# One-hots from unshifted ids, compared with 8 r + c of each partition, in a DLRM tower

## The edit

The ids stay as they were loaded. A tile of 128 x 8 holds 8 r + c in partition r, column c, and compare c takes column c as its scalar, where it took the constant c. ScalarE's shifts leave its order, with their semaphore; VectorE waits for the ids' DMA itself.

```diff
@@ START, SLOT1, SLOT: the steps i and j are gone @@
-START = ("i0 s0 s1 i1 s2 l0 s3 l1 r0 i2 s4 l2 s5 l3 r1 s6 l4 s7 l5 r2 s8 l6 s9 l7 r3 j0 l8 j1 l9 r4 f "
-         "n0 r5 n1 n2 r6 n3 n4 r7 j2 r8")
+START = ("s0 s1 s2 l0 s3 l1 r0 s4 l2 s5 l3 r1 s6 l4 s7 l5 r2 s8 l6 s9 l7 r3 l8 l9 r4 f "
+         "n0 r5 n1 n2 r6 n3 n4 r7 r8")
...
-        row_i = sb("row_i", [P, 1], i32)
-        row_f = sb("row_f", [P, 1], fp32)
+        row_i = sb("row_i", [P, RPP], i32)
+        row_f = sb("row_f", [P, RPP], fp32)
...
-            nc.gpsimd.iota(row_i[:], [[1, 1]], base=0, channel_multiplier=-RPP)
+            nc.gpsimd.iota(row_i[:], [[1, RPP]], base=0, channel_multiplier=RPP)
...
-            def shift_ids(h, par, j):
-
-                a, b = IDS[par][j]
-                if isinstance(h, int) and h == 0 and par == 0 and j == 0:
-                    act.wait_ge(row_f_made, 1)
-                act.wait_ge(ids_loaded[j], DMA * (chunk(h, par) + 1))
-                nc.scalar.activation(ids_bc[:, a:b, :], ids_bc[:, a:b, :], ACT.Identity,
-                                     bias=row_f[:, 0:1]).then_inc(ids_shifted, 1)
-
...
-                    dve.wait_ge(ids_shifted, chunk(h, par) * len(IDS[0]) + starts.index(u) + 1)
+                    dve.wait_ge(ids_loaded[starts.index(u)], DMA * (chunk(h, par) + 1))
...
                 for c in range(RPP):
                     last = nc.vector.tensor_scalar(onehot[0:TP, lookup_place(u), c, :],
-                                                   ids_bc[0:TP, u, :], float(c), None, ALU.is_equal)
+                                                   ids_bc[0:TP, u, :], row_f[0:TP, c:c + 1], None, ALU.is_equal)
...
+            dve.wait_ge(row_f_made, 1)
             for u in range(LOOKUPS[0]):
```

More of the change, by code:

```diff
@@ L52 @@
 LAYER2, LAYER3 = 4, 5
-START = ("i0 s0 s1 i1 s2 l0 s3 l1 r0 i2 s4 l2 s5 l3 r1 s6 l4 s7 l5 r2 s8 l6 s9 l7 r3 j0 l8 j1 l9 r4 f "
-         "n0 r5 n1 n2 r6 n3 n4 r7 j2 r8")
-SLOT1 = "d0 j0 d1 l5 d2 d3 r0 l6 d4 d5 l7 d6 d7 r1 j1 l8 r2 f n0 n1 r3 n2 r4 n3 r5 n4 r6 r7 j2 r8"
-SLOT = ["m0 j0 m1 r0 m2 m3 r1 m4 d0 d1 m5 d2 d3 l5 r2 d4 d5 l6 d6 d7 l7 r3 j1 l8 l9 r4 f n0 n1 r5 n2 r6 n3 j2 r7 n4 r8",
-        "m0 j0 m1 r0 m2 m3 r1 m4 d0 d1 m5 d2 d3 l5 r2 d4 d5 l6 d6 d7 l7 r3 j1 l8 r4 f n0 n1 r5 n2 r6 n3 j2 r7 n4 r8"]
+START = ("s0 s1 s2 l0 s3 l1 r0 s4 l2 s5 l3 r1 s6 l4 s7 l5 r2 s8 l6 s9 l7 r3 l8 l9 r4 f "
+         "n0 r5 n1 n2 r6 n3 n4 r7 r8")
+SLOT1 = "d0 d1 l5 d2 d3 r0 l6 d4 d5 l7 d6 d7 r1 l8 r2 f n0 n1 r3 n2 r4 n3 r5 n4 r6 r7 r8"
+SLOT = ["m0 m1 r0 m2 m3 r1 m4 d0 d1 m5 d2 d3 l5 r2 d4 d5 l6 d6 d7 l7 r3 l8 l9 r4 f n0 n1 r5 n2 r6 n3 r7 n4 r8",
+        "m0 m1 r0 m2 m3 r1 m4 d0 d1 m5 d2 d3 l5 r2 d4 d5 l6 d6 d7 l7 r3 l8 r4 f n0 n1 r5 n2 r6 n3 r7 n4 r8"]
 SLOT_LAST = "m0 m1 r0 m2 m3 r1 m4 d0 d1 m5 d2 d3 l5 r2 d4 d5 l6 d6 d7 l7 r3 l8 r4 f r5 r6 r7 r8"
@@ L188, in dlrm_tower @@
         iotas_made = sem("iotas_made")
-        ids_shifted = sem("ids_shifted")
         row_f_made = sem("row_f_made")
@@ L463, in run @@
                 for kind, x in steps(order):
[L464 to L467, removed]
                     if kind == "d":
```

## What the kernel has to compute

```python
e = jnp.stack([tbl_0[ids[:, 0]], ..., tbl_25[ids[:, 25]]], axis=1)      # (2048, 26, 128)
sd = jnp.einsum('bfd,bd->bf', e, dense)
ss = jnp.einsum('bfd,bgd->bfg', e, e)
iu, ju = jnp.triu_indices(26, k=1)
z = jnp.concatenate([dense, sd, ss[:, iu, ju]], axis=1)
h = jnp.concatenate([z, dense], axis=1)                                 # (2048, 607)
h = jnp.maximum(h @ W_top1 + b_top1, 0.0)                               # 512
h = jnp.maximum(h @ W_top2 + b_top2, 0.0)                               # 256
return h @ W_top3                                                       # (2048, 1)
```

## Baseline

| | |
|---|---|
| median of 3 runs | 566.14 us (565.67 to 573.84) |
| the profiled execution, its own time | 558.6 us |
| its span | 556.8 us |
| TensorE busy (weight loads) | 401.6 us (361.3 us) |
| VectorE busy | 186.7 us |
| ScalarE busy | 211.6 us |
| GpSimd busy | 258.0 us |
| mean granted TensorE clock | 0.859 |

### One profiled run, no edit

The page is one execution under the profiler, slowest core; times in us unless marked ns, Lnnn a source line. Parts: engine busy times, 40 slices in busy tenths (PEclk is TensorE's granted clock), DMA queues, the critical chain, the costliest instruction groups (busy, mean ns, idle before and its releaser), DMA issues.

```text
span 556.8 us, 9727 instructions
## 1 busy us (share of the span) xinstructions
PE 401.6 (72%) x3976; PEld 361.3 (65%) x3976; DVE 186.7 (34%) x684; ACT 211.6 (38%) x312; POOL 258.0 (46%) x270
## 2 busy tenths in 40 slices
PE   2603957777449869787849895688749887597898
PEld 2602856677338858577737895487747876496776
DVE  3503934263201544034420462124520355132300
ACT  3402733344313343334333352335334344255422
POOL 6774866336752266614664256524665256300000
PEclk9955896888778898879888997789888898799699
DMA  7951133325210152102511053102521042102030
GB/s 184 249 136 52 44 82 102 109 55 150 60 38 25 36 143 69 46 13 64 149 47 39 21 132 88 40 25 47 146 69 38 21 107 86 29 3 66 25 87 2
DMA packets 44509, 40.70 MB, mean 73 GB/s; under 512 B 29943, under 2 KB 36335, under 8 KB 44464
## 3 DMA queue, kind: packets, MB, share of 16 engines
q1 hardware_dynamic: 36016, 22.75, 15.8%
q0 software_dynamic: 8448, 17.32, 12.0%
HBM read 34.29 MB, written 5.76 MB: 72 GB/s over the span
## 4 chain that ended last, share of the span: by engine, by line
PE 53%; another core or an unknown queue 15%; issue 14%; ACT 8%; DVE 6%; DMA 2%; SPq 1%; DVEq 0%; ACTq 0%
PE oh_ps L590 23%; PE dot_ps L609 14%; PE mlp_ps L634 7%; DVE onehot L518 5%; PE mlp_ps L645 4%; PE tr_ps L575 4%; ACT feat L418 3%; ACT feat L423 2%; PE mlp_ps L653 1%; ACT ids_bc L407 1%; DMA dots<-tbl_dram 1%; DVE table_lo L505 1%; DMA dots_scratch<-rows 1%; ACT h L438 1%
## 5 line engine op out<-in xcount | busy, mean ns | idle before, releaser
L382 POOL DMA_INDIRECT rows<-tbl_dram,idx_sb x264 | 257.5, 975 | 220.8 <-PE tr_ps L575 101.2
L518 DVE TENSOR_SCALAR onehot<-ids_bc 125x256 fp32r<-125x256 int16 x608 | 137.9, 298 | 159.6 <-issue 53.6
L590 PE MATMUL oh_ps<-onehot,table_hi 125*128 125x256 f32 x608 | 106.8, 324 | 63.6 <-issue 30.8
L590 PEld LDWEIGHTS oh_ps<-onehot,table_hi 125*128 125x128 f32 x608 | 90.8, 220 | 70.8 <-issue 37.5
L423 ACT ACTIVATE feat<-oh_ps 128x256 f32<-128x256 f32 x76 | 51.8, 690 | 157.9 <-remote 66.5
L590 PE MATMUL oh_ps<-onehot,table_lo 125*128 125x256 f32 x608 | 96.2, 305 | 2.3 <-issue 2.1
L609 PE MATMUL dot_ps<-feat 128*54 128x52 f32 x2048 | 77.1, 235 | 23.2 <-issue 21.4
L590 PEld LDWEIGHTS oh_ps<-onehot,table_lo 125*128 125x128 f32 x608 | 88.6, 214 | 3.5 <-issue 3.1
L609 PEld LDWEIGHTS dot_ps<-feat 128*54 128x54 f32 x2048 | 69.6, 150 | 31.8 <-issue 27.6
L418 ACT ACTIVATE feat<-tr_ps 128x512 f32<-128x512 f32 (+1 forms) x72 | 82.5, 1146 | 15.4 <-remote 9.3
L527 DVE COPY dots<-dot_ps 54x416 f32<-54x416 f32 x56 | 32.2, 593 | 161.4 <-remote 123.4
(11 more groups left out here) (26 smaller groups left out, 72.6 us busy)
## 6 DMA issues: line engine op xcount, KB each, us to landing
dots_scratch<-dots SPq DMA_DIRECT2D x28, 175.5 KB
rows<-tbl_dram,idx_sb POOLq DMA_INDIRECT x264
ids_bc<-ids_t_dram SPq DMA_DIRECT2D x12, 256.0 KB
feat<-tbl_dram SPq DMA_DIRECT2D x6, 480.0 KB
zt<-dots_scratch SPq DMA_DIRECT2D x14, 117.0 KB
dots<-tbl_dram SPq DMA_DIRECT2D x3, 480.0 KB
ids_bc<-ids_t_dram SPq DMA_DIRECT2D x4, 320.0 KB
dense_sb<-dense_f_dram SPq DMA_DIRECT2D x8, 128.0 KB
```

What stands on the lines that cost most here:

```text
L382: nc.gpsimd.indirect_dma_start(rows[:, g, t, :], None, tables[UNIT[par][u][k]], bass.IndirectOffsetOnAxis(ap=idx_sb[:, par, g * TILES + t: ...
L518: last = nc.vector.tensor_scalar(onehot[0:TP, lookup_place(u), c, :], ids_bc[0:TP, u, :], float(c), None, ALU.is_equal)
L590: last = nc.tensor.matmul(lookup_psum(u), part[0:TP, u, c * D:(c + 1) * D], onehot[0:TP, lookup_place(u), c, :], start=(part is table_hi a ...
```

## A guess before measuring

The prediction took a relay between TensorE, VectorE and ScalarE to bound the kernel at slot level. It summed 566.1 - 5.6 (shifts on the chain) - 0.5 (start) + 1 (column operand) = 561 us, between 553 and 569.

## Measured

Slower: a run takes 1.2% more time than it did.

The change makes the kernel slower: the ratio of the times after to those before is 1.0121, with a 95% interval of 1.0077 to 1.0166. The medians of 19 runs each are 572.43 us after and 568.26 us before.

What follows compares the result with a forecast made beforehand.

Steps and rivals of the forecast that it cites:

- I expect the same rate with perhaps 5 to 10 ns more each: VectorE's 608 one-hot compares: a column scalar keeps the constant's rate and adds perhaps 5 to 10 ns to each.
- the term of 1 us: Cost of the column operand on the chain: some 15 groups of eight compares, each compare slightly longer, about 1 us.
- 15 groups: VectorE's one-hots on the chain that ended last: 5% of it, 28 us or some 15 groups of eight compares.
- The rival: Column operand slows VectorE's compares some 130 ns each, 16 us over 15 groups: 576 us or more; slower by over 2%: 0.07.
- The gain from the shifts: 24 shifts leave ScalarE, 22.6 us busy, mostly waiting time; 5.6 us on the chain and 0.5 us more come off.
- the chain's pieces: ScalarE's shifts of the ids on the chain that ended last: 1%, 5.6 of 556.8 us, to be saved.
- 0.5 us for the start: At the start, first one-hots gain about 1 us without the shift; table loads take most back; 0.5 us counted.
- The copy behind a shift: On ScalarE, the copy of transposed rows behind a 1.07 us shift comes earlier by that shift.

## Review

### Why the prediction was wrong

**The main cause.** What made the kernel slower is the scalar operand of the compares. Read from a column of the partition, it adds a fixed 60 ns to each, and VectorE's group of eight grew from 1.82 to 2.39 us (medians of all 76 groups, from the start of the first compare to the end of the last), which makes it longer than the lookup of some 2.0 us that it feeds. With this operand alone, and ScalarE's shifts left in, the kernel was 1.91% slower than before (0.6 to 3.2%; by the medians of all runs 0.7%). With the shifts gone, the kernel took 572.43 us with the column and 561.12 us with the constant. The whole change is 1.21% slower (0.77 to 1.66%). Whether the column does harm in another way than by the length of the group is not shown: six small compares in its place, ahead of each group, made the kernel 2.8% slower (0.6 to 5.0%), but GpSimd's gathers and the clock changed with them.

**The step that failed: "I expect the same rate with perhaps 5 to 10 ns more each".** The forecast took the compare with a column operand to cost nearly what it costs with a constant. The rate did stay, 0.52 ns an element with either. But each compare took 60 ns more, six to twelve times what was allowed for: 286 ns against 347 ns at 256 elements, measured side by side in a run that adds compares at the kernel's very end, when the other engines are done. In the sum the term of 1 us should have been 15 groups x 0.57 us = 9 us, and the sum 566.1 - 5.6 - 0.5 + 9 = 569 us, no gain but a loss. The trace of the kernel before has no compare with a column, so nothing in it priced the operand, and the forecast put a number there without a row. The Trainium skill ("DVE: scalar operands, raw-bit mode, write accounting and state across instructions", section 1, Scalar operands) says of a scalar read through a pointer, one value per partition, that a "bf16 scale or an int32 index then needs no cast beforehand and does not take up the second tensor stream". The scalar here is fp32, and the equal rates agree with that sentence; what cost the time was the fixed part.

**The rival was of the right kind and the wrong mechanism.** It had the column make the compares slow by losing the rate, some 130 ns each at 256 elements, and a time of 576 us. The loss is half of that and does not grow with size: 60 ns at 128 elements, 61 at 256, 60 at 1024.

**The groups on the path.** The forecast counted 15 groups of eight on the chain, and took that number as given. It rose: with the column alone one-hots are 13% of a span of 566.8 us, 74 us, or some 32 groups of 2.3 us. Not all of that is loss, since the share of the lookup matmuls fell from 23% to 16% as the chain went through VectorE where it had gone through TensorE; and 15% of the chain before, 21% with the column, is time to which the trace gives no name. Two places show what it cost. Where two lookups follow one another, TensorE waited for the first one-hot and in most places not for the second; with the column it waited longer for the first, and in five places of six for the second too, and the six took 44.5 us where they took 37.2 us. And in the start VectorE makes a one-hot and the low part of a table in turn, with hardly a pause: there the six steps from the fifth group to the eleventh took 16.8 us with the constant and 20.1 to 21.1 us with the column (in the profile of the kernel before, where the fifth group came early, the last five of these steps took 14.4 us, and 16.7 us in that of the kernel after). Together that is some 12 us, in single executions, against a measured 4 us (medians of all runs) to 11 us (the ratio, 1.91% of 567 us) by which that kernel was slower. VectorE's total grew by 44 us, so at most about a quarter of the added time reached the end; the rest fell into waits.

**The gain from the shifts.** The forecast took 5.6 us for the chain's pieces, which is 1% of the span (the seven pieces add up to 6.5 us), and 0.5 us for the start. With the shifts gone and the constant kept, the kernel took 0.9955 of the time before (0.9900 to 1.0011): 2.5 us at the middle, not told apart from nothing, with an edge of 5.7 us; by the medians of all runs it was 5.8 us. So a gain is likely, and the 6.1 us that were forecast are not shown: they lie just beyond the one figure and near the other. The copy behind a shift did move up as the forecast says: it started 0.45 us behind the copy before it, where it had started 1.68 us behind. The 0.5 us of the start did not come: with the shifts, in the run that only adds compares at the kernel's very end, the fifth group began at 54.6 us and the eleventh at 71.4 us; without them it was 54.7 and 71.5 us.

**The sum.** A gain of about 2.5 us and a loss of about 11 us give some 8 us; the whole change measured 1.21%, 7 us. By the medians of all runs the change is 4 us, from 568.26 to 572.43 us. The forecast was 561 us, at most 569 us, from a median of 566.14 us over three runs, so 2 us of the distance are the kernel before itself; the rest is mostly the column's term, some 8 us too small. The change did stay within 2%, as the forecast had most likely, but as a loss and not as the gain that the forecast added up.

### What to carry to other kernels

Before work is moved from an engine with spare time into an operand of the engine that hands over, price that operand by itself: many small instructions make even a fixed 60 ns count, here 8 in each group and 608 in all. Compare the producer's time for one buffer with the consumer's time for it, not busy shares: VectorE was busy for a third of the span, and yet its group of 1.82 us stood right under the 2.0 us of a lookup, so that half a microsecond more made it the slower of the two. And the number of such hand-overs on the chain is not fixed: it grows when they get longer.

### What the runs showed of the hardware

- A VectorE compare of int16 into fp32r took 220, 286 and 686 ns at 128, 256 and 1024 elements with a constant, and 280, 347 and 746 ns with a column of the partition as its scalar: 60 ns more at each size, at a rate of 0.52 ns an element.
- That rate is two elements in the time in which the subtraction of 1024 fp32 elements with two inputs does about one (1.21 us for 1024). The Trainium skill ("VectorE: DVE Perf Modes", section "The perf-mode tier table (the rule you actually need)") gives `tensor_scalar` twice the rate of `tensor_tensor` for fp32 in SBUF; the compares here read int16 and write fp32r, and their rate stands to that of the subtraction in about the same way, with the column operand too.
- Six more compares of 16 elements (168 ns each by record, 0.47 us for six) in each group came with long gathers on GpSimd: 39 of 264 took over 1.3 us, up to 5.1 us, where it was 3 of 264, up to 1.75 us, in the kernel before; the median stayed at 944 ns. Single long ones stand in other runs as well, one of 11.4 us with the shifts gone and the constant kept. The reason is open.
